# A decoder block in four phases: phases that prepare the next one's beginning, and a time mix with two decay tiles, an earlier load of x, paired matmuls and another order of the gate's projection

### Which function is being tuned?

```python
# layer 0, time mix (32 heads of S = 16)
xa = ln(x, ln1_w, ln1_b);  sx = concat([state[:, 1][:, None], xa[:, :-1]], 1) - xa
t = tanh((xa + sx * maa_x) @ maa_w1).reshape(B, L, 5, -1)
mw, mk, mv, mr, mg = einsum('blfd,fdc->blfc', t, maa_w2)      # one per mix
xw = xa + sx * (maa_w + mw)                                   # and so xk, xv, xr, xg
w = exp(-exp(time_decay + tanh(xw @ decay_w1) @ decay_w2))
r, k, v, g = xr @ Wr.T, xk @ Wk.T, xv @ Wv.T, silu(xg @ Wg.T)
# over the rows: out = r * (faaaa * (k v) + s);  s = k v + w * s
x = x + (group_norm(outs) * g) @ Wo.T
# layer 0, channel mix
x = x + sigmoid(xr2 @ fWr.T) * (square(relu(xk2 @ fWk.T)) @ fWv.T)
# layer 1: self attention, cross attention (16 heads), mlp
x = x + attention(ln(x) @ w_qkv + b_qkv, ltor_mask) @ w_ao + b_ao
x = x + attention(ln(x) @ w_q + b_q, source @ w_kv + b_kv, cross_mask) @ w_co + b_co
out = x + gelu(ln(x) @ w1 + b1) @ w2 + b2
```

### What was edited?

In the time mix `decay_e` becomes two tiles that alternate, and the exponential follows its matmuls at once. x is loaded three batches ahead. The mixers' and the decay's second weights, 64 rows deep, are laid out in both halves of the rows, half the columns in each; ScalarE writes each tanh of the mixes twice, once for each half. A mixer waits for its own tanh only. The gate's projection precedes the variance.

The channel mix splits the self attention's weights, one chunk per batch, and at its end makes the layer norm of the attention's batch 0 and the first two tiles of its q and k. The attentions do the same for the mlp: its first three groups of w1 are split in the last two steps, and groups 0 and 1 of the hidden layer of batch 0 are multiplied at the end. Tiles and banks that are passed on belong to a `Shared`; `credit` raises the counts of what was already done.

```diff
 # time mix
-        w_mix2 = sb("w_mix2", [P, 3, C])
+        w_mix2 = sb("w_mix2", [P, len(MIXES), C // 2])
-        decay_e = sb("decay_e", [P, CT, L])
+        decay_e = [sb(f"decay_e{i}", [P, CT, L]) for i in range(2)]
...
-            def step(n, par, prev_batch, next_batch, second_next):
+                load_x(2, 0)
+
+            def step(n, par, prev_batch=True, next_batch=True, third_next=True):
                 load_unit(n, par, RING - 1)
-                if second_next:
-                    load_x(n + 2, par)
                 if next_batch:
                     load_s0(n + 1, 1 - par)
                 load_unit(n, par, RING)
                 if prev_batch:
                     load_residual(n - 1)
-                for u in range(RING + 1, UNITS):
+                load_unit(n, par, RING + 1)
+                if third_next:
+                    load_x(n + 3, 1 - par)
+                for u in range(RING + 2, UNITS):
                     load_unit(n, par, u)
...
                 for f in (2, 1, 0, 3, 4):
-                    r = act.activation(mix_act[f % 2 * 64:f % 2 * 64 + DM, f // 2, :],
-                                       ps_turn[f % 4 * DM:f % 4 * DM + DM, f // 4, :], ACT.Tanh)
-                r.then_inc(mix_acted.sem, 1)
+                    for row in (0, P // 2):
+                        r = act.activation(mix_act[row:row + DM, f, :],
+                                           ps_turn[f % 4 * DM:f % 4 * DM + DM, f // 4, :], ACT.Tanh)
+                    r.then_inc(mix_acted.sem, 1)
...
-            def decay(n):
+            def decay(n, par):
                 act.wait_ge(proj_ps.sem, proj_ps.at(n, W))
-                act.wait_ge(wide_done.sem, wide_done.all(n - 1))
+                act.wait_ge(wide_done.sem, wide_done.all(n - 2))
...
                 if next_batch:
                     decay_tanh(n + 1)
+                    decay(n + 1, 1 - par)
                 if prev_batch:
                     norm_scale(n - 1)
...
                 if next_batch:
-                    decay(n + 1)
                     r_out(n + 1, 1 - par)
...
             def mixer(n, j):
+                pe.wait_ge(mix_acted.sem, mix_acted.at(n, j + 1))
                 if j == 0:
-                    pe.wait_ge(mix_acted.sem, mix_acted.all(n))
...
-                rows = slice(f % 2 * 64, f % 2 * 64 + 64)
-                for c in range(CT):
-                    r = pe.matmul(ps_mix[:, c, :], w_mix2[rows, f // 2, c * P:(c + 1) * P], mix_act[rows, f // 2, :],
-                                  start=True, stop=True)
+                for i in range(CT // 2):
+                    for half in range(2):
+                        rows = slice(half * P // 2, (half + 1) * P // 2)
+                        r = pe.matmul(ps_mix[:, half * CT // 2 + i, :], w_mix2[rows, f, i * P:(i + 1) * P],
+                                      mix_act[rows, f, :], start=True, stop=True)
...
                     if u == 1:
-                        if prev_batch:
-                            variance(n - 1, 2 if next_batch else 1)
                         if not prev_batch:
                             now_part(n, 0, "mixed")
                         project(n, 4, "g")
+                        if prev_batch:
+                            variance(n - 1, 2 if next_batch else 1)
 # channel mix
+            def next_projections():
+
+                pe.wait_ge(split.done.sem, 6 + 4)
+                pe.wait_ge(next_split.sem, 1)
+                pe.wait_ge(relu_done.sem, relu_done.all(B - 1))
+                for f, out in ((0, shared.bank(1)), (1, shared.bank(0))):
+                    for m in range(2):
+                        for c in range(CT):
+                            split_product(pe, out[:, m, :], [a[:, c, m * P:(m + 1) * P] for a in shared.wide[f]],
+                                          [a[:, c, :] for a in shared.lnT], c == 0, c == CT - 1)
+
+            ln.tensor_turn(pe, 0)
+            for n in range(B):
+                back(n)
+            next_projections()
 # attentions
             def finish(n):
                 turn(n, PAIRS - 1)
-                mix(n, n % 2, 3, False)
+                pe.wait_ge(resplit.done.sem, 14)
+                pe.wait_ge(ln_split.sem, ln_split.all(n + 1))
+                pe.wait_ge(masked.sem, masked.all(n))
+                ff_hidden(0, (0,))
+                mix(n, n % 2, 3)
+                ff_hidden(0, (1,))
                 spread_inverse(n)
+                ff_hidden(0, (2, 3))
+                pe.wait_ge(probT_done.sem, probT_done.all(n))
+                ff_hidden(1, (0,))
                 pe.wait_ge(x_added.sem, x_added.at(n - 1, 1))
                 pe.wait_ge(mixed_split.sem, mixed_split.all(n))
                 by_rows(out_ps, mixedT_parts, wo, 0, 0)
                 pe.wait_ge(x_added.sem, x_added.all(n - 1))
                 by_rows(out_ps, mixedT_parts, wo, 1, 1)
+                ff_hidden(1, (1, 2, 3))
 # mlp
+            def step(n, par, first=False):
+                if not first:
+                    hidden(n, 1)
+                hidden(n, 2)
+                if first:
+                    pe.wait_ge(split.done.sem, 2)
+                output(n, 0)
+                if first:
+                    pe.wait_ge(split.done.sem, 4)
+                hidden(n, 3)
...
```

More of the change, by code:

```diff
@@ L82, in over_batches, with over_first_and_batches @@
     step(B - 2, 0)
+    last(B - 1, 1)
+def over_first_and_batches(eng, first, step, last):
+    first()
+    step(0, 0, True)
+    with eng.Fori(0, B // 2 - 1) as i:
+        for par in (1, 0):
+            step(i * 2 + (2 - par), par)
     last(B - 1, 1)
@@ L922, in decay_out @@
                 pe.wait_ge(dec_acted.sem, dec_acted.all(n))
-                for c in range(CT):
-                    r = pe.matmul(ps_proj[:, c, :], w_dec2[:, c * P:(c + 1) * P], dec_act[:, :],
-                                  start=True, stop=True)
+                for i in range(CT // 2):
+                    for half in range(2):
+                        rows = slice(half * P // 2, (half + 1) * P // 2)
+                        r = pe.matmul(ps_proj[:, half * CT // 2 + i, :], w_dec2[rows, i * P:(i + 1) * P],
+                                      dec_act[rows, :], start=True, stop=True)
                 r.then_inc(proj_ps.sem, 1)
@@ L1166, in first @@
                     split.sync_load(sp, i)
-            def step(n, par):
-                load(n + 1, 1 - par)
+                for i in range(2):
+                    sp.dma_start(shared.att_vecs[i][:, :, :], weights[("sa_vecs", "ca_vecs")[i]]).then_inc(next_vecs_in.sem, 16)
+            first()
+            for n in range(B):
+                load(n + 1, (n + 1) % 2)
                 residual(n)
[L1172 to L1176, removed]
+                split.sync_load(sp, 6 + n)
+            sp.wait_ge(x_stored.sem, x_stored.all(B - 1))
         @block.vector
@@ L1233, in first, with next_lo @@
                     split.vector_lo(dve, i)
-            def step(n, par):
-                norm(n + 1, 1 - par)
-                kk_lo(n)
[L1238 to L1247, removed]
+            def next_lo():
+                dve.wait_ge(next_hi_done.sem, 1)
+                dve.tensor_tensor(shared.lnT[1][:, :, :], xc[:, :, 1:L + 1], shared.lnT[0][:, :, :], ALU.subtract)\
+                   .then_inc(next_split.sem, 1)
+            first()
+            for n in range(B):
+                norm(n + 1, (n + 1) % 2)
+                kk_lo(n)
+                if n < B - 1:
+                    mix(n + 1)
+                    mixed_lo(n + 1, "k", k_ps)
+                    mixed_lo(n + 1, "r", r_ps)
+                else:
+                    next_lo()
+                split.vector_lo(dve, 6 + n)
+                back(n, n % 2)
         @block.gpsimd
@@ L1251, in _ @@
             pool.wait_ge(consts_done.sem, 1)
-            over_batches(pool, lambda: ln.gpsimd_rstd(pool, 0), lambda n, par: ln.gpsimd_rstd(pool, n + 1),
-                         lambda n, par: None)
+            for n in range(B + 1):
+                ln.gpsimd_rstd(pool, n)
         @block.scalar
@@ L1295, in first, with next_hi @@
                     split.scalar_hi(act, i)
-            def step(n, par):
-                squares(n)
-                ln.scalar_out(act, n + 1, before=(xc, prev))
-                mixed_hi(n + 1, "k", k_ps)
+            def next_hi():
+                act.wait_ge(next_vecs_in.sem, 32)
+                ln.scalar_out(act, B, scale=shared.att_vecs[0][:, 0, :], shift=shared.att_vecs[0][:, 1, :])
+                act.wait_ge(ln.out_done.sem, ln.out_done.all(B))
+                act.activation(shared.lnT[0][:, :, :], xc[:, :, 1:L + 1], ACT.Copy).then_inc(next_hi_done.sem, 1)
+            first()
+            for n in range(B):
+                squares(n)
+                if n < B - 1:
+                    ln.scalar_out(act, n + 1, before=(xc, prev))
+                    mixed_hi(n + 1, "k", k_ps)
+                else:
+                    next_hi()
```

(73 more changed lines are left out.)

353 lines of the change are left out of this document (165 added, 188 removed).

### What does the profiler show before the change?

How to read it: one execution, slowest core, us unless ns; L and a number is a source line. 1 busy time by engine, 2 the same in 40 slices (tenths; PEclk the granted TensorE clock), 3 DMA queues, 4 the chain that set the end, 5 groups by cost and what they waited for, 6 DMA issues and landing times. The chain is left out here.

```text
span 2153.9 us, 36075 instructions
## 1 busy us (share of the span) xinstructions
PE 1931.5 (90%) x12938; PEld 1541.6 (72%) x12938; DVE 1571.9 (73%) x2713; ACT 963.5 (45%) x2338; POOL 471.5 (22%) x238
## 2 busy tenths in 40 slices
PE   9888899988998659968999998999999958999998
PEld 7566566665665348857887887777778747999897
DVE  4787888878888937746777778787777747666764
ACT  2312323223231234436777777777777733232231
POOL 0243433424334400000010001111111012223321
PEclk9889989989898779989999999999999979999999
DMA  5435545445444332231110012121111051100000
GB/s 188 103 93 126 132 102 130 117 118 119 107 129 118 100 117 72 84 125 60 38 33 30 30 49 96 63 79 46 45 44 35 21 164 50 36 24 19 19 20 20
DMA packets 67381, 167.03 MB, mean 78 GB/s; under 512 B 9568, under 2 KB 25056, under 8 KB 58400
## 3 DMA queue, kind: packets, MB, share of 16 engines
q1 hardware_dynamic: 62880, 156.80, 25.6%
q10 hardware_dynamic: 4352, 8.39, 1.2%
HBM read 140.01 MB, written 25.17 MB: 77 GB/s over the span
## 5 line engine op out<-in xcount | busy, mean ns | idle before, releaser
L677 POOL TENSOR_TENSOR tm_unit<-tm_unit,tm_kT 128x2040 f32<-128x2040 f32 x64 | 266.6, 4165 | 458.5 <-DVE tm_unit L576 370.5
L1795 ACT ACTIVATE at_prob<-at_low,at_low_min 128x256 f32<-128x256 f32 x512 | 254.0, 498 | 162.4 <-DVE at_low_min L1594 155.4
L569 DVE TENSOR_TENSOR_SCAN tm_unit<-tm_wide,tm_unit 128x512 f32<-128x512 f32 x256 | 291.8, 1203 | 0.4
L1586 DVE TENSOR_TENSOR at_low<-at_ps_score,at_mask_neg 128x512 f32<-128x512 f32 x256 | 164.7, 685 | 159.7 <-PE at_ps_score L1939 157.3
L1594 DVE CUSTOM_DVE_ANT_0 at_low<-at_low,at_mask_add 128x256 f32<-128x256 f32 x512 | 205.7, 458 | 0.0
L1730 POOL TENSOR_TENSOR at_res<-at_res,at_bo 128x1024 f32<-128x1024 f32 x16 | 38.8, 2424 | 640.0 <-DMA at_res<-x_stage 640.0
L231 PE MATMUL ff_ps_hid<-ff_lnT_hi,ff_w_hi 128*128 128x256 f32 x512 | 146.7, 286 | 7.1 <-issue 4.4
L576 DVE TENSOR_TENSOR tm_unit<-tm_unit,tm_rT 128x2048 f32<-128x2048 f32 x64 | 148.4, 2318 | 0.1
L233 PE MATMUL ff_ps_hid<-ff_lnT_hi,ff_w_lo 128*128 128x256 f32 x512 | 146.0, 285 | 0.0
L232 PE MATMUL ff_ps_hid<-ff_lnT_lo,ff_w_hi 128*128 128x256 f32 x512 | 145.7, 285 | 0.0
L1803 ACT ACTIVATE at_stage<-at_ps_turn 128x512 f32<-128x512 f32 x256 | 136.1, 582 | 9.6 <-PE at_ps_turn L1949 4.9
(11 more groups left out here) (264 smaller groups left out, 5068.3 us busy)
## 6 DMA issues: line engine op xcount, KB each, us to landing
tm_unit<-v_rows SPq DMA_DIRECT2D x64, 1024.0 KB
at_x<-x_stage SPq DMA_DIRECT2D x16, 512.0 KB, 4.1
at_res<-x_stage SPq DMA_DIRECT2D x16, 512.0 KB, 3.8
x_stage<-at_res SPq DMA_DIRECT2D x16, 512.0 KB, 2.8
ff_stage<-in_w SPq DMA_DIRECT2D x16, 512.0 KB, 5.3
tm_x<-in_x SPq DMA_DIRECT2D x8, 512.0 KB, 17.4
tm_res<-in_x SPq DMA_DIRECT2D x8, 512.0 KB, 12.7
x_stage<-tm_res ACTq DMA_DIRECT2D x8, 512.0 KB, 14.6
```

What stands on the lines that cost most here:

```text
L569: r = dve.tensor_tensor_scan(buf[:, i, :], decays, buf[:, i, :], 0.0, ALU.mult, ALU.add)
L677: pool.tensor_tensor(buf[:, :, 1:L], buf[:, :, 1:L], kT[par][:, c, 1:L].unsqueeze(1).broadcast_to([P, UW, L - 1]), ALU.mult)\
L1586: dve.tensor_tensor(low[h % LIVE][:, :, :], ps_score[h % 2][:, :, :], mask_neg[m][:, :, :], ALU.mult)\
L1795: r = act.activation(prob[h % LIVE][:, t, :], low[h % LIVE][:, t, :], ACT.Exp, bias=low_min[h % LIVE][:, t:t + 1], scale=-1.0, accum_out=r ...
```

### How long did it take before?

| | before |
|---|---|
| time, median of 3 runs | 2147.96 us (2146.89 to 2166.93) |
| the profiled execution: time, span | 2155.72 us, 2153.9 us |
| TensorE (PE) busy, share of the span | 1931.5 us, 90% |
| VectorE (DVE) | 1571.9 us, 73% |
| ScalarE (ACT) | 963.5 us, 45% |
| GpSimd (POOL) | 471.5 us, 22% |

### What did the forecast say?

No single engine was taken to fill the time mix: VectorE and TensorE wait for each other. 40 us there, 18 us and 17 us at the two later boundaries sum to 75 us, so 2073 us, range 2045 to 2108 us.

### Did it help?

Change in run time: -3.0%.

| | before | after |
|---|---|---|
| time, median | 2147.43 us (2143.14 to 2166.93) | 2087.31 us (2078.33 to 2090.42) |
| ratio to before | | 0.9696, 95% interval 0.963 to 0.9762 |
| the profiled execution: span | 2153.9 us | 2088.6 us |
| TensorE busy | 1931.5 us, 90% | 1870.8 us, 90% |
| VectorE busy | 1571.9 us, 73% | 1582.2 us, 76% |

What follows compares the result with a forecast made beforehand.

Steps and rivals of the forecast that it cites:

- 40 us in the time mix: Time mix: three cuts of VectorE's idle time, 24 + 20 + 16 = 60 us, of which 40 us are kept.
- the second boundary: Attentions to mlp: weights split earlier and first projections moved ahead take 17 us of 26.4 us idle plus slow matmuls.
- the discount: Time mix: 60 us cut to 40 us, since VectorE's roughly 70 us a batch and TensorE's work come near the limit.
- 24 us for the paired mixers: Time mix: mixer matmuls paired on the array's row halves save 5 us a batch and half of VectorE's 48.5 us idle.
- 20 us for x: Time mix: loading x sooner removes most of VectorE's 21.7 us idle for x, counted as 20 us.
- 16 us for the decay: Time mix: a second decay tile removes TensorE's 2.4 us before r's projection and most of VectorE's 18.6 us for rT.
- the last batch gains nothing: Time mix, last batch: it is VectorE-bound, so the change gains nothing there.
- The first boundary: Channel mix to attentions: first projections run during the last rows' adding and storing; 18 us of 22.0 us are taken.
- The rival that the prediction named: Whole kernel: halves don't overlap, x delays units, splitting delays TensorE: 2155 us; slower by over 1% had chance 0.02.
- Halves of the array that don't overlap: Rival's first part, time mix: the paired mixer matmuls on the two row halves don't overlap; no separate size given.
- An x that delays the loads of the units: Rival's second part, time mix: x's earlier load delays unit loads, so 21.7 us comes back as waits for units.
- Added splitting that takes back what the boundaries give: Rival's third part, channel mix and last attention batches: splitting delays TensorE by the boundaries' gain plus some 7 us.

### Why was the prediction right on the time and wrong in its parts?

The forecast was 2073 us, 75 us less than before, in a range from 2045 to 2108 us; 2087.31 us were measured. It was a sum of 40 us in the time mix, 18 us at the boundary between channel mix and attentions, and 17 us at the boundary to the mlp. Two of the three terms were off by much, in opposite directions, and one cost was not in the sum. The time mix gave 36 us more than foretold, the second boundary about 15 us less and the missing cost was some 24 us; that these nearly cancelled is luck.

**The main cause of the outcome is VectorE's waits in the time mix.** Three of its waits fell: for the mixers (TensorE), for x (a load), and for r (ScalarE and TensorE behind the single decay tile). Its idle time in the steady batches went from 98.3 to 25.3 us, and the time mix ended 76.0 us sooner. With x loaded late again and the rest of the change kept, the time mix ended 28.3 us later, with the mixers unpaired 18.0 us later, with a single decay tile 21.5 us later; with all three undone it ended 91.2 us later, and the kernel was 0.8% slower than before the change. So these three parts carry the whole gain. These are single traced executions; by the kernels' medians it is an estimated 33, 21, 28 and 80 us.

**The step that failed is the discount.** The prediction added the same three waits up to 60 us and then kept 40, since VectorE's own work and TensorE's would come close to the limit and return part as other waits. Little came back: in the steady batches VectorE's idle time fell by 73.0 us and the stretch by 61.0 us, and the difference is VectorE's own work, busy for 503.7 us in place of 491.7 us. VectorE's 70 us a batch left room, and the batch shrank until it was busy for 95%. TensorE didn't stay close by: its busy time in that stretch fell from 538.3 to 474.0 us, with mixers that are 4.2 us a batch shorter and a granted clock of 0.96 in place of 0.92. The prediction's 24 us for the paired mixers stand beside 18.0 us measured, its 20 us for x beside 28.3 us, its 16 us for the decay beside 21.5 us. The mechanism of each was right, and that the last batch gains nothing held too: the last two results came 61.3 and 25.6 us after the ones ahead of them before the change, 62.6 and 25.5 us after it.

**The first boundary held.** Of 18 us foretold, the stretch from the channel mix's last added rows to the first score shrank by 20.9 us (30.4 to 9.5 us). The channel mix took 4.9 us longer, which the sum had not counted. It now holds the splitting of the attention's weights and two projections, and VectorE's busy time there went from 110.9 to 123.6 us; no run separates the two.

**The second boundary did not hold.** Of 17 us, the mlp's part gave 8.0 us (410.4 to 402.4 us), and the end of the attentions took more. With TensorE's jumps removed, the attentions took 771.6 us against 764.9 us before and the rest 401.8 us against 410.4 us: 1.9 us together, a rough figure from two chips. The work moved forward meets waits of its own, though no run undid it to price them. With the loops, in the last step of the attentions TensorE waited 6.1 us for a copy of ScalarE that stood behind the splitting of w1, which in its turn waited for its loads; in the mlp's first batch it waited 13.8 us for the splitting of w1 and w2, which is now spread among the gelus.

**The cost that was missing is TensorE's jump back in the attentions.** Two steps of the first loop took 55.4 and 53.8 us in place of 45.6 us, and one of the second, behind a gap of 3.4 us, 51.3 us in place of 48.6 us. With TensorE's loops written out, the attentions took 24 us less and the kernel 2050.38 us, a ratio of 0.9583 in place of 0.9696. With the loops kept and the code moved by 172 instructions, to the place that it had before within blocks of 256 instructions, the gaps at the jumps were gone and about 14 of the 24 us came back. So the change lost that part by moving code, not by what the code does; the other 10 us stay open. Without the loss the sum would have passed the foretold 75 us: 76.0 us in the time mix, 20.9 - 4.9 = 16 us at the first boundary and about 2 us at the second are 94 us, and the kernel with the loops written out took 89.2 us less than the kernel before on its chip (2139.58 us). The Trainium skill ("Runtime: NRT & Kernel Launch", Instruction fetch mechanics) says that instructions are fetched in blocks of 256 and that a taken branch to a block outside the current window of two stalls for the fetch; for TensorE it gives room for 2048 instructions, which is eight blocks. The gaps behind the jumps, and 105 against 79 packets on the queue of instructions, agree with the stall. The window of two doesn't: the shifted loop of 1,638 instructions lies in seven blocks, and jumped back without a gap. Eight blocks agree with the first loop, which stalled where it lay in eight; the second loop lay in seven and still had its gap of 3.4 us.

The rival that the prediction named had three parts. Halves of the array that don't overlap didn't come: the mixers took 5.7 us where they took 9.9 us. An x that delays the loads of the units came without a price that shows: GpSimd waited longer for units, 64.1 us in place of 23.1 us in the steady batches, but its waits for VectorE fell by more, from 354.9 to 219.0 us, and VectorE has no wait for GpSimd there. Added splitting that takes back what the boundaries give came in part: the channel mix took 4.9 us longer, and about 15 of the 17 us at the second boundary are missing, though how much of either is the splitting no run shows.

What stays open: which block of the loop is missing at the jump and how many are held; why TensorE's stop at the one jump of the time mix was 7.8 us after the change, 2.3 us before it, and 2.4 us in the kernel with the shifted attentions, whose time mix is the same code; and why the time mix with the three parts undone ended 7 us later than that of before.

### What carries over to other kernels?

Where two engines wait for each other, look for the one whose own work will be the bound in the end, and count its idle time, wait by wait; here 73.0 us of idle time gave 61.0 us in the steady batches, where a third had been taken off in advance. Work that is moved ahead over a boundary brings its weights, copies and waits along, so the last step before the boundary has to be summed too, not only the gap. When code is added ahead of a long loop, look behind its jump for idle "issue" time on the engine with the most instructions; writing the loops out on that engine alone was worth 24 us here. Before two stretches of single executions are subtracted, compare each execution with its kernel's median.

### What did the runs show of the hardware that was not expected?

- A loop of TensorE with 1,638 instructions (counted in the built program) jumped back without a gap when it began 0.52 into a block of 256 instructions, before the change and with the code shifted, and cost 8 to 10 us a time when it began at 0.85. The gaps themselves are 5.3 and 5.6 us; behind them the matmuls ran at a granted clock of 0.50 for some 4 us. What the rest is was not measured.
- The place is not all: at the one jump of the time mix TensorE stood still for 2.4 to 8.2 us in seven kernels whose code for it up to there is equally long and equally placed.
- Semaphore increments are not free on TensorE: 172 in a row delayed its next matmul by 26.2 us beyond 5.0 us that it would have waited, so at least 0.15 us each.
- What executions of one kernel differ by seems to lie in the time mix: behind it, five kernels with the same code took 1385.9 to 1390.2 us, while executions of the kernel before spread over 22 us.
